# 16-head attention: the order of the two maxima products and the two score products within a slot

**Profile.** The page is one execution under the profiler, slowest core; times in us unless marked ns, Lnnn a source line. Parts: engine busy times, 40 slices in busy tenths (PEclk is TensorE's granted clock), DMA queues, the critical chain, the costliest instruction groups (busy, mean ns, idle before and its releaser), DMA issues.

```text
span 1298.0 us, 22282 instructions
## 1 busy us (share of the span) xinstructions
PE 1148.4 (88%) x8240; PEld 779.4 (60%) x8272; DVE 833.3 (64%) x1900; ACT 830.2 (64%) x1849; POOL 410.7 (32%) x391
## 2 busy tenths in 40 slices
PE   5999999999999986888888888886777898998997
PEld 3455555554555533566666666665455787777996
DVE  4867677677767716777788877785576445445232
ACT  2576777766676674788888888884334454444352
POOL 2410100102010006887777877772231001001000
PEclk8999999999999998999999999999799999999999
DMA  5300000000000001111110111101300000000000
GB/s 158 107 1 17 17 1 17 1 17 1 17 17 1 1 1 33 30 28 23 31 28 22 32 29 23 30 20 40 102 25 9 1 1 1 9 1 9 1 9 9
DMA packets 33532, 29.80 MB, mean 23 GB/s; under 512 B 15204, under 2 KB 26256, under 8 KB 33040
## 3 DMA queue, kind: packets, MB, share of 16 engines
q1 hardware_dynamic: 32992, 27.78, 8.4%
q10 hardware_dynamic: 432, 0.59, 0.1%
HBM read 13.15 MB, written 1.05 MB: 11 GB/s over the span
## 4 chain that ended last, share of the span: by engine, by line
PE 66%; DVE 17%; ACT 8%; issue 5%; POOL 2%; DMA 1%; SPq 0%; POOLq 0%; ACTq 0%; DVEq 0%
PE psum L252 9%; PE psum L227 9%; PE psum L1169 8%; PE psum L236 8%; ACT b_p L771 4%; DVE a_mx L394 3%; PE psum L709 3%; PE psum L662 3%; PE psum L1158 2%; DVE b_t L832 2%; PE psum L1160 2%; PE psum L1159 2%; PE psum L615 2%; PE psum L276 2%; PE psum L693 2%
## 5 line engine op out<-in xcount | busy, mean ns | idle before, releaser
L394 DVE TENSOR_REDUCE a_mx<-psum 128x1 f32<-128x1024 f32 x256 | 304.7, 1221 | 111.5 <-PE psum L252 111.3
L342 ACT ACTIVATE a_p<-psum 128x512 f32<-128x512 f32 x512 | 269.7, 602 | 117.5 <-PE psum L236 116.7
L252 PE MATMUL psum<-a_alone,a_q 128*128 128x512 f32 x512 | 220.2, 437 | 13.2 <-DVE a_mx L394 7.8
L236 PE MATMUL psum<-a_shifted,a_alone 128*128 128x512 f32 x512 | 200.4, 397 | 1.8 <-ACT a_p L342 1.8
L252 PEld LDWEIGHTS psum<-a_alone,a_q 128*128 128x128 f32 x512 | 95.5, 189 | 141.0 <-DVE a_mx L394 81.6
L1301 ACT ACTIVATE d_h<-psum 128x512 f32<-128x512 f32 x128 | 75.9, 598 | 125.5 <-PE psum L1160 120.2
L771 ACT ACTIVATE b_p<-psum,b_mx,b_ss 128x128 f32<-128x128 f32 x256 | 113.8, 455 | 43.4 <-DVE b_mx L900 42.6
L227 PE MATMUL psum<-a_p,a_v 128*9 128x512 f32 x1024 | 133.8, 595 | 2.7 <-ACT a_oT L371 2.7
L1169 PE MATMUL psum<-d_pj,d_h 128*128 128x128 f32 x1024 | 118.5, 275 | 0.8 <-ACT d_h L1301 0.8
L1169 PEld LDWEIGHTS psum<-d_pj,d_h 128*128 128x128 f32 x1024 | 116.8, 192 | 1.9 <-issue 1.2
L236 PEld LDWEIGHTS psum<-a_shifted,a_alone 128*128 128x128 f32 x512 | 95.6, 188 | 31.0 <-ACT a_p L342 16.3
(11 more groups left out here) (195 smaller groups left out, 2289.6 us busy)
## 6 DMA issues: line engine op xcount, KB each, us to landing
b_va<-b_v SPq DMA_DIRECT2D x60, 128.0 KB, 2.3
a_alone<-a_k SPq DMA_DIRECT2D x32, 128.0 KB, 2.4
b_rot<-in_c_rot SPq DMA_DIRECT2D x2, 1024.0 KB, 7.7
d_fc_in<-in_fc_w SPq DMA_DIRECT2D x8, 256.0 KB, 2.6
d_pj<-in_proj_w SPq DMA_DIRECT2D x8, 256.0 KB, 5.0
b_wqkv<-in_wqkv SPq DMA_DIRECT2D x2, 768.0 KB
x<-in_x SPq DMA_DIRECT2D x4, 256.0 KB, 4.5
f_h<-x SPq DMA_DIRECT2D x32, 32.0 KB
```

What stands on the lines that cost most here:

```text
L236: mm(out, alone[u // 2 % 2][:, hh, kt * P:(kt + 1) * P], shifted[u % 2][:, :], start=True, stop=True).then_inc(a_soon, 1)
L252: done = mm(out[i], qrows[G % 3][:, q0:q0 + P], alone[G % 2][:, hh, i * BANK:(i + 1) * BANK], start=True, stop=True)
L342: act.activation(probs[t % PROBS][:, :], out, ACTF.Exp, scale=1.0 / float(DH0) ** 0.5).then_inc(a_act, 1)
L394: vec.reduce_max(mx[u % 2][:, qt, hh:hh + 1], psum[:, 2 * (k % 2):2 * (k % 2) + 2, :].rearrange("p a k -> p (a k)"), AXX).then_inc(a_dve, 1)
```

**Starting point.**

- time, median of 3 runs: 1302.84 us (1299.56 to 1304.41)
- profiled execution: time, span: 1299.74 us, 1298.0 us
- TensorE products (PE) busy: 1148.4 us, 88% of the span
- weight loads (PEld) busy: 779.4 us, 60%
- VectorE (DVE) busy: 833.3 us, 64%
- ScalarE (ACT) busy: 830.2 us, 64%
- PE, PEld, DVE, ACT busy from 200 to 300 us: 97.58, 51.36, 75.28, 70.02 us
- mean granted TensorE clock: 0.977

**Computes.**

```python
q = (x @ Wq).reshape(n, s, H, DH)      # n=2, s=1024, H=16, DH=8
k = (x @ Wk).reshape(n, s, H, DH)
v = (x @ Wv).reshape(n, s, H, DH)
attn = jnp.einsum('nqhd,nkhd->nqkh', q, k) * scale
attn = jax.nn.softmax(attn, axis=-2)
z = jnp.einsum('nqkh,nkhd->nqhd', attn, v).reshape(n, s, d)
z = jnp.einsum('nqd,de->nqe', z, Wout)
return x + z
```

**Modification.** In a slot that has both kinds of work the order was: first half of the maxima, first score, second half of the maxima, second score. Now both halves of the maxima stand first and both scores behind them. The semaphore that releases VectorE's reduction is raised by the second maxima product, as before.

```diff
                         q0 = half * BANK + qt * P
                         done = mm(out[i], qrows[G % 3][:, q0:q0 + P], alone[G % 2][:, hh, i * BANK:(i + 1) * BANK],
                                   start=True, stop=True)
-                        if i:
-                            done.then_inc(a_later, 1)
-                        if pieces:
-                            score(pieces[i][1])
+                    done.then_inc(a_later, 1)
+                    for use in pieces:
+                        score(use[1])
```

**Effect.** New time over old: 1.0025, so close to no change.

With the maxima products in a row the kernel takes 1305.24 us (median of 20 runs, 1301.74 to 1308.56), against 1301.84 us before (20 runs, 1298.14 to 1304.86). The ratio is 1.0025, with a 95% interval from 1.0014 to 1.0037: 3.4 us slower, clear of the scatter and small.

A forecast was written before the change was run, and what follows sets the result against it. TensorE was taken to set the pace, 3.01 us per pair of slots. Losses of 4 to 10 and 1 to 3 us against a gain of 1 to 3 gave about 5 us slower: 1308 us, 1298 to 1319 8 times in 10.

The forecast's parts named there:

- The mechanism: In slots mixing maxima and scores, the first score's exponential ends at 1.60 us, 0.11 us late for the fourth score's load.
- the price of a plain pair: Per pair of slots mixing maxima and scores: 0.03 to 0.08 us lost, with the handoff.
- its three terms: In the 16-head attention: 4 to 10 us lost over about 120 pairs, 1 to 3 lost beside ScalarE copies, 1 to 3 gained.
- The loss per pair: Fourth score's load no longer hidden, its product takes 0.33 instead of 0.23 us: 0.03 to 0.08 us lost with the handoff.
- the step that was given: Exponential ends at 1.60 us; the fourth product, behind an unhidden load, is through at 1.93 plus the handoff instead of 1.94.
- The number of pairs: About 120 pairs of slots in the attention were taken to lose 0.03 to 0.08 us each, 4 to 10 us together.
- Pairs with other ScalarE work: Where ScalarE also copies keys, queries or outputs, the lost slack costs a little more: 1 to 3 us.
- The gain from the earlier maxima: VectorE gets its maxima pair 0.23 us earlier; part of 7.8 us idle before maxima products comes back: 1 to 3 us.
- The strongest way to the other side: In the mixed slots the exponential is still just in time and earlier maxima remove most VectorE waits: about 1297 us.
- The first term: Late fourth-score loads in about 120 pairs of slots mixing maxima and scores: 4 to 10 us lost.
- the second: Slack lost where ScalarE also copies keys, queries or outputs: 1 to 3 us.

**Why the prediction was right.**

The forecast was about 5 us slower, most likely within 0.5%; measured were 3.4 us slower (1301.84 to 1305.24 us). The forecast of 1308 us was made against a starting time of 1302.84 us, and the measured time lies 2.8 us below it. The mechanism and the price of a plain pair were right; that the sum came out near is in part luck, since its three terms were all mis-sized and the errors partly cancel.

**The main cause.** Three PSUM banks rotate under the scores, so the fourth score of a pair of slots needs the bank that the exponential of the first score empties. With both maxima products ahead, the first score starts one product (0.23 us) later, and so do the exponentials (1.00 instead of 0.77 us after the pair's start), while the fourth score stands where it stood. Its weight load, which was started at 1.49 us under the product before it, now waits for the exponential and starts at 1.65. With the row in the first slot of each pair alone the kernel was 3.8 us slower, the full cost; with the row in the second slot alone it took 1300.75 us against 1300.90, no cost. And with the first score's exponential cut to half of its columns the changed order became 3.7 us faster than the old order with the same cut (1295.48 and 1299.21 us). It is thus the time at which the exponentials end, and not the row of like products, that costs the time. The same shift reaches three kinds of pairs. In the traces the plain ones lose 2.0 us together, those with a projection in the second slot 3.0 and those that end with a wait for the copy of the output 1.9; the pairs with the output's transposes gain 3.3, and 3.6 us are left.

**The loss per pair** was put at 0.03 to 0.08 us. Measured were 3.056 instead of 3.017 us, 0.04 us. Right, and by the step that was given: the exponential ends at 1.60 us, as forecast, the handoff takes 0.05 more, and with 0.33 us for a product behind an unhidden load the fourth product is through at 1.98 instead of 1.94. The load comes 0.16 us late, and three quarters of that cost nothing.

**The number of pairs** was put at about 120 and all were taken as alike. Only 51 are of this kind, and they carry 2.0 us, below the 4 to 10 us that were forecast. Counting the slots in the trace by what stands in them would have shown it.

**Pairs with other ScalarE work**, on keys, queries and outputs, were put at 1 to 3 us as "a little more". Measured: 21 pairs lose 0.23 us each, 4.9 us together, more than all the plain ones. In 13 of them a projection stands behind the scores of the second slot. It takes the bank of the pair's second score and had already been waiting for that score's exponential, so there was no slack and the shift came through whole. Before, such a pair started at 198.65 us and the projection's load at 200.56; after, at 200.40 and 202.54:

```profile
200.56 0.30 PEld L276 LDWEIGHTS psum<-a_xT,a_wqk 128*128 128x128 f32 x2 [0.22 <-ACT a_p L342]
200.60 1.08 PE L276 MATMUL psum<-a_xT,a_wqk 128*128 128x512 f32 x2
```

```profile
202.54 0.30 PEld L275 LDWEIGHTS psum<-a_xT,a_wqk 128*128 128x128 f32 x2 [0.30 <-ACT a_p L341]
202.55 1.12 PE L275 MATMUL psum<-a_xT,a_wqk 128*128 128x512 f32 x2
```

The load moved from 1.91 to 2.14 us after the pair's start.

In the other 8 the pair ends with the first values group of a new unit (a unit is one group of 4 heads with 512 queries, eight values groups). It waits for ScalarE's copy of the output of the unit before; that copy stands behind the exponentials of the first slot and comes 0.23 us later. Before (pair from 215.34 us) and after (from 217.46 us):

```profile
217.08 0.59 ACT L371 COPY a_oT<-psum 128x512 f32<-128x512 f32 x1
...
217.72 1.04 PE L227 MATMUL psum<-a_p,a_v 128*9 128x512 f32 x8 [0.27 <-ACT a_oT L371]
```

```profile
219.43 0.59 ACT L370 COPY a_oT<-psum 128x512 f32<-128x512 f32 x1
...
220.07 1.05 PE L227 MATMUL psum<-a_p,a_v 128*9 128x512 f32 x8 [0.47 <-ACT a_oT L370]
```

The copy moved from 1.74 to 1.97 us after the pair's start, and these 8 pairs lost 1.9 us.

**The gain from the earlier maxima** was put at 1 to 3 us, read from the 7.8 us that the maxima products idled for the reduction. That was the wrong row: it hardly moved (7.6 us), and only 1.2 us of it lay in the stretch where the two kinds of product share slots. The gain was elsewhere, at the transposes of the output, which take a bank of the maxima and so wait for the reduction of the slot before. The reduction starts 0.23 us sooner, and 14 pairs fell from 3.85 to 3.61 us, 3.3 us together. This gain does not depend on the losses: with the first exponential cut to half, the changed order kept it (3.26 us against the old order with the same cut), while all three losses together shrank from 6.9 to 1.0 us.

**The sum.** Forecast were 4 to 10 us for the plain pairs, 1 to 3 for the others and 1 to 3 as gain, "about 5" in all, below the 7 us that the middles of these ranges give. Measured were 2.0, 4.9 and 3.3 us: 3.6 us in the trace, 3.4 in the medians. The first term was too large, the second too small and the gain a little too small.

**The strongest way to the other side**, the exponential just in time and about 1297 us, did not occur with the full exponential. Cut to half of its columns the exponential was in time, and the order then gained 3.7 us (1295.48 against 1299.21 us; 2.55 us in the traces), though at the output's transposes and not at the maxima products.

**What to carry to other kernels.**

Before products are reordered in a row that TensorE bounds, take the ring of banks under them and compute for each product when its bank is emptied and when its weight load is due, not when the product itself is due; slack counts down to the load, and the handoff comes out of it. Here the fourth score had 0.12 us between the end of the exponential and its load, 0.05 of them for the handoff, and the move took 0.23. Then count the slots by kind: those where a wait already ends on the moved engine pass a shift on whole (0.23 us each in 21 pairs), and those with some slack swallow most of it (0.04 us each in 51). Count the slots that gain by the same kinds: here 14 waits that ended on the earlier reduction gave back 3.3 of the 6.9 us lost.

**What the runs showed of the hardware.**

- A weight load that becomes late can cost much less than its lateness, where it had been started under the product before: 0.16 us late made the pair 0.04 us longer. Where the load had already been waiting, as the projections' had, 0.23 us late made the pair 0.23 us longer.
- The wait of the fourth score appears in the weight-load row only, so a product row without a gap does not show that nothing waits. Its product is even recorded at the same place, 1.72 us after the pair's start in the median of the 51 plain pairs before and after, although after the change its own load of 0.19 us starts at 1.65 only.
- Like products in a row (same weights twice, or the same moving operand twice) run neither faster nor slower than alternating ones: the starts stay about 0.23 us apart at a granted clock of 1.00 (2.4 GHz) from 200 to 300 us, and the pairs take 3.017 us both alternating and with the row in the second slot. Each product keeps its own weight load, also where the weights are the same as those before.
- The Trainium skill, page "TensorE: Matmul & The Clock Gate", section "The mechanism", says that a weight load overlaps products in flight only where its row group differs; a little before, it also lets a load that goes to the background weight buffer run ahead of them. The traces here do not bear out the first statement alone: in the kernel before, a score's load at 213.82 us covers all 128 rows, as does the product that had started at 213.59 us, and where products follow each other 0.23 us apart, loads of 0.19 us lie under them. The measurement decides; to which buffer a load goes no run here shows.

```profile
213.59 0.39 PE L236 MATMUL psum<-a_shifted,a_alone 128*128 128x512 f32 x1
213.82 0.19 PEld L236 LDWEIGHTS psum<-a_shifted,a_alone 128*128 128x128 f32 x1
```

- The same page, section "Back-to-back issue gap", gives about 216 ns as the isolated spacing of products with 512 columns and 131 ns as the sustained one. The 0.23 us measured here, sustained with a load before each product, lies near the first and far from the second.
